# Second layer: queries, keys and values projected a step earlier, weighing in one block per row, input rows turned at the end of the row before

## The diff under test

In the second layer the two weighing blocks of a row become one, in step 3. The input row is turned in step 7 of the row two before it, ahead of the second half of the output projection, with its copy on ScalarE behind that step's exponentials and its low part on VectorE as the last work of the step. The projections of queries, keys and values move from steps 1, 2 and 4 to steps 0, 1 and 2, and their copies and low parts go one step earlier with them; that of the gates stays in step 5. VectorE gates the outputs behind the maxima of step 4, no longer ahead of them, and copies the values right after. Turned probabilities of heads 0 and 1 get a second place for odd rows, in a buffer of the first phase.

```diff
--- before.py
+++ after.py
@@ -126,7 +126,8 @@
 
         abuf = sb("abuf", [P, 3, 2, CH])
         ya, sq = (sb(n, [P, 2, CH]) for n in ("ya", "sq"))
-        prod = sb("prod", [3 * BW, 2, CH])
+        prod_sb = sb("prod", [P, 2, CH])
+        prod = prod_sb[0:3 * BW]
         sum0 = sb("sum0", [P, 2, CH])
         bias_parts = nc.dram_tensor("bias_parts", [3, NH0, H, W], F32, kind="Internal").ap()
 
@@ -164,6 +165,11 @@
         v_sb = sb("v_sb", [P, 2, JT, MT * P])
         p_sb = sb("p_sb", [P, 4, JT, W])
         pT_sb = sb("pT_sb", [P, NH1, JT, W])
+        odd_pT = prod_sb[:, 0].rearrange("p (h t j) -> p h t j", h=2, t=JT)
+
+        def turned1(h, par):
+            return odd_pT[:, h] if par == 1 and h < 2 else pT_sb[:, h]
+
         nmax = sb("nmax", [P, 2, 2 * NH1])
         rsum = sb("rsum", [P, 2, 2 * NH1])
         rinv = sb("rinv", [P, 2 * NH1])
@@ -576,6 +582,22 @@
                         last = mm(psO[lo:lo + d, m, :], v_sb[:, par, u, h * d:(h + 1) * d], pT_sb[:, h, u, :],
                                   start=(u == 0), stop=(u == JT - 1), skip_group_check=True)
                 last.then_inc(S["av"], 1)
+
+            def weigh_values1(r, par):
+
+                for n in range(NH1):
+                    if not any((n in BY_DVE[NH1]) == (m in BY_DVE[NH1]) for m in range(n + 1, NH1)):
+                        copied(pe, S1, r, n, NH1)
+                pe.wait_ge(S1["ve"], r + 1)
+                wait(pe, S1["gate"], r)
+                for m in range(MT):
+                    for u in range(JT):
+                        for h in range(m * NH1 // MT, (m + 1) * NH1 // MT):
+                            lo = h * D1 % P
+                            last = mm(psO[lo:lo + D1, m, :], v_sb[:, par, u, h * D1:(h + 1) * D1],
+                                      turned1(h, par)[:, u, :],
+                                      start=(u == 0), stop=(u == JT - 1), skip_group_check=True)
+                last.then_inc(S1["av"], 1)
 
             def turn_sums(S, r, bank):
 
@@ -656,34 +678,31 @@
                                           start=(c + n == 0), stop=(c == MT - 1 and n == 2))
                     return last
 
+                def turn_row(r, par):
+                    pe.wait_ge(S1["ln"], r + 1)
+                    wait(pe, S1["ge"], r)
+                    for m in range(MT):
+                        for t in range(JT):
+                            last = nc.tensor.transpose(psJ[0][:, m, t * P:(t + 1) * P],
+                                                       xn[:, par, t, m * P:(m + 1) * P], ident_sb[:])
+                    last.then_inc(S1["xt"], 1)
+
+                if nxt and not cur:
+                    turn_row(0, 0)
                 for h in range(NH1):
-                    if nxt and h == 0:
-                        pe.wait_ge(S1["ln"], r + 2)
-                        wait(pe, S1["ge"], r + 1)
-                        for m in range(MT):
-                            for t in range(JT):
-                                last = nc.tensor.transpose(psJ[0][:, m, t * P:(t + 1) * P],
-                                                           xn[:, par, t, m * P:(m + 1) * P], ident_sb[:])
-                        last.then_inc(S1["xt"], 1)
                     if cur:
                         scores1(r, h, k % 2, b + 1)
                     if cur and h >= 2:
                         turn_probs(S1, r, h - 2, NH1)
                     if prv and h < 2:
                         turn_probs(S1, r - 1, h + 6, NH1)
-                    if prv and h == 0:
-                        weigh_values(S1, r - 1, 0, NH1, D1, (k - 1) % 2)
-                    if nxt and h == 1:
+                    if nxt and h == 0:
                         pe.wait_ge(S1["xte"], r + 2)
                         wait(pe, S1["ve"], r + 1)
                         project(1, split1["q"]).then_inc(S1["q"], 1)
+                    if nxt and h == 1:
+                        project(0, split1["k"]).then_inc(S1["k"], 1)
                     if nxt and h == 2:
-                        project(0, split1["k"]).then_inc(S1["k"], 1)
-                    if prv and h == 3:
-                        wait(pe, S1["fin"], r - 1)
-                        turn_sums(S1, r - 1, 2)
-                        weigh_values(S1, r - 1, 1, NH1, D1, (k - 1) % 2)
-                    if nxt and h == 4:
                         pe.wait_ge(S1["qe"], r + 2)
                         for t in range(JT):
                             for c in range(MT):
@@ -692,9 +711,15 @@
                                               split1["v"][:, e, c, :],
                                               start=(c + n == 0), stop=(c == MT - 1 and n == 2))
                         last.then_inc(S1["v"], 1)
+                    if prv and h == 3:
+                        wait(pe, S1["fin"], r - 1)
+                        turn_sums(S1, r - 1, 2)
+                        weigh_values1(r - 1, (k - 1) % 2)
                     if nxt and h == 5:
                         pe.wait_ge(S1["ke"], r + 2)
                         project(0, split1["g"]).then_inc(S1["g"], 1)
+                    if nxt and h == 7 and not (isinstance(r, int) and r + 2 >= NR1):
+                        turn_row(r + 2, k)
                     if prv and h >= 6:
                         pe.wait_ge(S1["oe"], r)
                         t = h - 6
@@ -744,9 +769,9 @@
                                          bias=nmax[:, par, 2 * h + t:2 * h + t + 1], scale=-1.0,
                                          accum_out=rsum[:, par, 2 * h + t:2 * h + t + 1]).then_inc(S["exp"], 1)
 
-            def copy_turned(S, g, h):
+            def copy_turned(S, g, h, to):
                 act.wait_ge(S["t"], g + 1)
-                nc.scalar.activation(pT_sb[:, h], psT[h % 2], ACT.Copy).then_inc(S["pt"], 1)
+                nc.scalar.activation(to, psT[h % 2], ACT.Copy).then_inc(S["pt"], 1)
 
             def gates(S, r, bank, par, half_bias):
 
...
@@ -781,24 +806,31 @@
             def row1(b, k, prv, cur, nxt):
                 r = b * 2 + k
                 par = (k + 1) % 2
+                def copy_row(r):
+                    act.wait_ge(S1["xt"], r + 1)
+                    wait(act, S1["g"], r)
+                    nc.scalar.activation(xnT[:, 0], psJ[0], ACT.Copy).then_inc(S1["xh"], 1)
+
+                if nxt and not cur:
+                    copy_row(0)
                 for h in range(NH1):
-                    if nxt and h == 0:
-                        act.wait_ge(S1["xt"], r + 2)
-                        nc.scalar.activation(xnT[:, 0], psJ[0], ACT.Copy).then_inc(S1["xh"], 1)
-                    if nxt and h == 2:
+                    if nxt and h == 1:
                         for hh in range(HH1):
                             wait(act, l1_stacked[par][hh], (b + k) * (16 * HH1))
                         act.wait_ge(S1["q"], r + 2)
                         nc.scalar.activation(qk_sb[:, par, 0], psJ[1], ACT.Copy, scale=-SCALE1).then_inc(S1["qh"], 1)
-                    if nxt and h == 3:
+                    if nxt and h == 2:
                         act.wait_ge(S1["k"], r + 2)
                         nc.scalar.activation(qk_sb[:, par, 2], psJ[0], ACT.Copy).then_inc(S1["kh"], 1)
                     if (cur and 2 <= h < 6) or (prv and h == 1):
-                        copy_turned(S1, r * NH1 + h - 2, (h - 2) % NH1)
+                        n = (h - 2) % NH1
+                        copy_turned(S1, r * NH1 + h - 2, n, turned1(n, (k if h >= 2 else k - 1) % 2))
                     if nxt and h == 6:
                         gates(S1, r + 1, 0, par, gb1)
                     if cur:
                         exponentials(S1, r, h, NH1, k % 2)
+                    if nxt and h == 7 and not (isinstance(r, int) and r + 2 >= NR1):
+                        copy_row(r + 2)
 
             each_row(act, NR1, 2, row1)
 
@@ -930,8 +962,8 @@
                                        in1=psJ[bank].rearrange("p m j -> p (m j)"),
                                        op0=ALU.add, op1=ALU.mult).then_inc(S["gr"], 1)
 
-            def gate_outputs(S, r):
-                dve.wait_ge(S["av"], (r + 1) * 2)
+            def gate_outputs(S, r, blocks):
+                dve.wait_ge(S["av"], (r + 1) * blocks)
                 dve.wait_ge(S["gr"], r + 1)
                 v.tensor_tensor(og_sb[:], psO, gr_sb[:], ALU.mult).then_inc(S["gate"], 1)
 
...
@@ -992,31 +1024,36 @@
             def row1(b, k, prv, cur, nxt):
                 r = b * 2 + k
                 par = (k + 1) % 2
+                def low_row(r):
+                    low_part(xnT[:, 1], xnT[:, 0], psJ[0], 1.0, S1["xh"], S1["xte"], r + 1)
+
+                if nxt and not cur:
+                    low_row(0)
                 for h in range(NH1):
-                    if prv and h == 4:
-                        gate_outputs(S1, r - 1)
                     if cur:
                         bias_and_max(S1, r, h, NH1, k % 2, nbias1)
-                    if nxt and h == 0:
```

(15 more changed lines are left out.)

## The computation

```python
def _L1_conv_ref(in_data, nonbatched_bias, Wq, Wk, Wv, Wg, gating_bias, Wo, bo):
    ...
    q = proj(Wq) * scaling
    k = proj(Wk)
    v = proj(Wv)
    logits = jnp.einsum('abhqc,abhkc->abhqk', q, k)
    logits = logits + nonbatched_bias[:, None]
    weights = jax.nn.softmax(logits, axis=-1)
    wavg = jnp.einsum('abhqk,abhkc->abhqc', weights, v)
    b1, b2, H, L, c = wavg.shape
    wavg = wavg.transpose(0, 1, 3, 2, 4).reshape(b1, b2, L, H * c)
    gate = jax.nn.sigmoid(jnp.einsum('abld,ed->able', in_data, Wg) + gating_bias)
    wavg = gate * wavg
    out = jnp.einsum('able,oe->ablo', wavg, Wo) + bo
    return out

x = x + _L0_conv_ref(_gn(x), ...)
x = x + _L1_conv_ref(_gn(x), ...)
```

## The kernel as it stood

| what | us |
|---|---|
| median of 3 runs (4809.03 to 4817.46) | 4812.21 |
| the profiled execution, its span | 4804.68, 4802.9 |
| second layer, stretch 3200 to 3700: busy TensorE / VectorE / ScalarE / GpSimd | 500.00 / 438.98 / 424.74 / 185.81 |
| granted TensorE clock in that stretch | 1.00 of full speed |
| TensorE on the chain of waits, one projection of 12 matmuls (L655 or L691) | 1.31 |
| half of the output projection (L703), turning an input row (L665), turning the sums (L585) | 0.66, 0.44, 0.44 |
| from one turning of an input row to the next (3603.51 to 3618.39), one row | 14.88 |
| VectorE: gating the outputs (L936), copying the values (L940), mean of one | 0.69, 0.69 |
| stretch 3200 to 4200 (67 rows): VectorE waiting for scores, ScalarE waiting for maxima | 113.9, 127.1 |
| same stretch: weight loads idle ahead of scores (134 times), ahead of weighing (135 times), put down to issue | 55.2, 22.5 |

### One profiled run, no edit

How to read it: one execution, slowest core, us unless ns; L and a number is a source line. 1 busy time by engine, 2 the same in 40 slices (tenths; PEclk the granted TensorE clock), 3 DMA queues, 4 the chain that set the end, 5 groups by cost and what they waited for, 6 DMA issues and landing times.

```text
span 4802.9 us, 136268 instructions
## 1 busy us (share of the span) xinstructions
PE 4579.5 (95%) x40196; PEld 3592.0 (75%) x40196; DVE 3959.4 (82%) x12015; ACT 3806.7 (79%) x11656; POOL 2185.5 (46%) x1950
## 2 busy tenths in 40 slices
PE   4549999999999999999999989999999999999999
PEld 0007777777777777777777767888888888888887
DVE  6767888888888888888888878888888888888888
ACT  3437888888888888888888868888888888888887
POOL 3005555555555555555555543333333333333333
PEclk7869999999999999999999999999999999999999
DMA  8974555555555555555545533444444444444443
GB/s 331 336 273 128 134 137 138 135 133 132 135 138 136 136 132 133 135 139 135 136 131 133 137 98 101 105 106 106 106 106 106 106 106 106 106 106 107 107 105 92
DMA packets 492432, 648.94 MB, mean 135 GB/s; under 512 B 82672, under 2 KB 319600, under 8 KB 492400
## 3 DMA queue, kind: packets, MB, share of 16 engines
q1 hardware_dynamic: 492400, 648.55, 48.9%
HBM read 242.42 MB, written 70.25 MB: 65 GB/s over the span
## 4 chain that ended last, share of the span: by engine, by line
PE 92%; DMA 3%; SPq 2%; DVE 1%; issue 1%; ACT 1%; POOL 0%; POOLq 0%; DVEq 0%; ACTq 0%
PE ps L560 18%; PE ps L576 16%; PE ps L599 11%; PE ps L655 10%; PE ps L539 10%; PE ps L550 5%; PE ps L637 5%; PE ps L585 4%; PE ps L631 3%; PE ps L703 3%; PE ps L691 3%; DMA abuf<-in_ln_b_dram 1%; DMA p_sb<-in_ln_b_dram 1%; PE ps L507 1%; PE ps L665 1%
## 5 line engine op out<-in xcount | busy, mean ns | idle before, releaser
L743 ACT ACTIVATE p_sb<-ps,nmax 128x256 f32<-128x256 f32 x4096 | 1922.9, 481 | 496.7 <-DVE nmax L912 483.7
L912 DVE CUSTOM_DVE_ANT_0 ps<-ps,nbias 128x256 f32<-128x256 f32 x4096 | 1654.7, 448 | 343.9 <-PE ps L550 224.6
L560 PE MATMUL ps<-ident_sb,p_sb 128*128 128x128 f32 x8192 | 1230.5, 273 | 0.4 <-ACT p_sb L743 0.4
L749 ACT ACTIVATE pT_sb<-ps 128x512 f32<-128x512 f32 x1664 | 1003.2, 603 | 123.0 <-PE ps L560 118.8
L560 PEld LDWEIGHTS ps<-ident_sb,p_sb 128*128 128x128 f32 x8192 | 960.1, 141 | 21.7 <-ACT p_sb L743 1.0
L743 ACT ACTIVATION_READ_ACCUMULATOR p_sb<-ps,nmax 128x1 f32 x4096 | 856.9, 209 | 0.0
L576 PE MATMUL ps<-pT_sb,v_sb 128*64 128x256 f32 (+1 forms) x8192 | 829.1, 388 | 0.0
L945 DVE SCALAR_TENSOR_TENSOR qk_sb<-ps,qk_sb 128x512 f16<-128x512 f32 x768 | 528.7, 688 | 200.4 <-ACT qk_sb L767 195.5
L539 PE MATMUL ps<-stacked 128*128 128x256 f16 x4096 | 618.0, 274 | 4.5 <-DMA stacked<-qk_sb 2.8
L422 POOL TENSOR_TENSOR sqr<-x 128x512 f32<-128x512 f32 x128 | 133.3, 1041 | 1004.9 <-DVE x L977 1004.9
L912 DVE DVE_READ_ACCUMULATOR2_ANT nmax<- 128x1 f32 x4096 | 577.3, 141 | 0.0
(11 more groups left out here) (129 smaller groups left out, 8048.5 us busy)
## 6 DMA issues: line engine op xcount, KB each, us to landing
stacked<-qk_sb SPq DMA_DIRECT2D x3072, 64.0 KB, 2.0
stacked<-qk_sb SPq DMA_DIRECT2D x1024, 128.0 KB, 2.3
x_in<-in_x_dram SPq DMA_DIRECT2D x128, 256.0 KB, 3.1
w_in<-in_ln_w_dram SPq DMA_DIRECT2D x128, 256.0 KB, 3.4
b_in<-in_ln_b_dram SPq DMA_DIRECT2D x128, 256.0 KB, 3.6
x_dram<-x SPq DMA_DIRECT2D x128, 256.0 KB, 2.2
ya<-x_dram SPq DMA_DIRECT2D x128, 256.0 KB, 2.7
out_dram<-sq SPq DMA_DIRECT2D x128, 256.0 KB, 2.2
```

The costliest lines, as they stand in the source:

```text
L560: last = nc.tensor.transpose(psT[h % 2][:, u, t * P:(t + 1) * P], p_sb[:, h % 4, t, u * P:(u + 1) * P], ident_sb[:])
L743: nc.scalar.activation(p_sb[:, h % 4, t, :], psS[h % 2][:, t, :], ACT.Exp, bias=nmax[:, par, 2 * h + t:2 * h + t + 1], scale=-1.0, accum_o ...
L749: nc.scalar.activation(pT_sb[:, h], psT[h % 2], ACT.Copy).then_inc(S["pt"], 1)
L912: last = v.tensor_tensor_reduce(psS[h % 2][:, t, :], psS[h % 2][:, t, :], nbias[:, h, t, :], 1.0, BIG, ALU.add, ALU.min, nmax[:, par, 2 * ...
```

## Timing with the edit

The kernel now needs 5.4% more time.

| kernel | median, us | against the kernel before, with 95% interval |
|---|---|---|
| before | 4812.26 | |
| after the change | 5071.65 (5071.35 to 5073.58) | 1.0539 [1.0521, 1.0557] |

The change costs 259 us, 5.4%. The profiled execution has a span of 5070.1 us.

The account below looks back on a forecast made before the run. TensorE was taken to bound the second layer: -0.25 + 1.3 + 0.4, near 1.45 us a row, 185 us over 128 rows, gives 4997 us, said as 4990, 8 times in 10 between 4890 and 5060.

Parts of the forecast that it names:

- Where the time is decided: Second layer: TensorE, busy 500.00 of 500 us, bounds the kernel; only work leaving it and its new waits count.
- What weighing in one block saves: Second layer's weighing: one of two changes into and out of the quarter-array products goes, saving 0.25 us a row, 32 us.
- The wait at the queries: Queries after step 7's turning: chain some 3.75 us, TensorE's work in between 2.42, so TensorE stands about 1.3 us.
- The wait in steps 4 to 7: Step 7's scores wait for head 5's exponentials, a later output projection for GpSimd's split; overlapping, about 0.4 us a row.
- The values: Projection of the values, moved from step 4 to step 2: the sum held no wait of TensorE for it.
- The discount: Final step of the sum: the two waits may share a little, so 4997 us was lowered to 4990.
- The other side: VectorE and ScalarE run ahead, queries never wait, only the 32 us are left: 4780 us; faster by over 0.2% had 0.10.

## Afterwards

### Why the prediction was right in its direction and wrong in its size

Forecast were 4990 us, between 4890 and 5060, and slower at 0.87; measured were 5071.65, against 4812.26 before. The kernel became slower because TensorE, which had no idle time in this layer, now waits twice in each of the 128 rows. At the queries it waits 1.40 us (179 us in all): the input row is turned in step 7, its copy stands behind the exponentials of that step on ScalarE and its low part last on VectorE, so the queries come 3.84 us after the scores of step 7, and TensorE has 2.4 us of other work for that time, where it had 4.16 before. At the output projection it waits 0.82 us (105 us), for the gating on VectorE and the split on GpSimd behind it. The first is shown by moving only the copy and the low part forward in their two queues, 4933.7 us in place of 5071.7; the second by putting only the projection of the values back to step 4, 4963.1 us. Both edits together took 4866.0 us.

- Where the time is decided: the prediction held that TensorE bounds the second layer, so that only its work and its waits count. Right: the losses at TensorE's starts account for 2.04 of 2.06 us a row.
- What weighing in one block saves: forecast 0.25 us a row, measured 0.23, 29 us in all (two blocks of 1.00 us became one of 1.87, with one lead-in of 0.10 instead of two). The Trainium skill, TensorEngine Tiling (Array Packing), Key Properties, says that a change of the tiling mode drains TensorE. What the traces show fits that: weight loads stand 0.41 us behind a block and 0.17 ahead of it, in both kernels, once per block. Done alone in the kernel before, the single block still lost 90 us (4899.6 us), because the half that left step 0 had covered the chain to the queries, which then came 0.74 us late.
- The wait at the queries: forecast 1.3 us from 3.75 us of chain less 2.42 us of TensorE's work; measured 1.40, with a chain of 3.84 in the row read. The mechanism was right and the size a little short: the hand-overs from ScalarE to VectorE and from there to TensorE had 0.06 us in the sum and took 0.04 and 0.13. The margin was thin already in the kernel before, about 0.1 us, so nearly all that left TensorE's work ahead of the queries came back as a wait.
- The wait in steps 4 to 7: forecast 0.4 us, measured 0.82. This step failed. The prediction named two chains behind the weighing (exponentials of head 5 for the scores of step 7; gating and split for the output projection), added up neither, and gave one price for both. That price is near what the exponentials alone would have cost, 0.4 to 0.5 us by an estimate from the trace after; the scores of step 7 in fact did not wait, as the longer chain hid this. The longer one was the split: 0.58 us from the scores to the maxima of head 4, 0.73 to the gating behind them, 0.88 to GpSimd, 1.91 for its two operations and the hand-over, 4.10 us in all against 3.28 of TensorE's work. The two operations of GpSimd, 0.62 and 1.16 us, were in no term of the sum. With the values put back to step 4 alone the wait goes (4963.1 us); with the gating put back ahead of the maxima alone it goes too, and small waits for exponentials come in its place (4987.8 us).
- The values: forecast without a wait, measured 0.05 us late, as the low part of the queries ends just too late.
- The discount: 4997 was made 4990 because the waits "may share a little". They end 4.5 us apart in the row (3601.36 and 3605.87), and a row adds up with both in full (16.92 us, measured 16.94). The missing 0.42, 0.10 and 0.05 us a row (73 us) and these 7 us make 80 of the 82 us between forecast and result.
- The other side, that VectorE and ScalarE would run ahead and the queries never wait (4780 us): did not happen. The copy stood behind exponentials that need the scores of step 7.

Two things in the explanation are argued and not shown by a run of their own: how much of the 0.41 and 0.17 us is the drain itself, and what would be left with all orders mended at once, the gating included. The best variant run, with copy and low part early and the values in step 4, took 4866.0 us, still 1.2% over the kernel before.

### What to carry to other kernels

Work of the bounding engine that seems misplaced may be the cover of a chain through other engines. Before it is moved or merged, lay that chain out end to end, each queue it passes and each thing that stands ahead of it there, GpSimd too, and compare with the bounding engine's work that is left between its two ends. "Two rows ahead" says nothing in itself: what counts is the work between the producer's last piece and the first use, and here a copy behind one step's exponentials, with the low part behind the final sum, cost 138 us. Where two chains start at one place and end on the same engine, price both and take the longer; and expect that curing one wait uncovers the next, as here the edits that gave 138 and 109 us apart gave 206 together.

### What the runs showed of the hardware that was not expected

The idle time that the profile shows for TensorE is less than what a wait costs. At the queries it shows 1.27 us idle and the start is 1.44 us late; at the output projection 0.66 and 0.82. The last matmuls' records run on for 0.16 us (four turnings are 0.60 us in the timeline and 0.44 start to start, and the profile's ends of matmuls are modelled), and a stream without a wait would have started the next ones in that time. Over 1000 us 59 rows show 112 us of idle TensorE, 1.9 us a row, and lost 2.3 (1.40, 0.82 and 0.05).
